# Probabilities times V in float32, two key blocks in the two column halves of the array

**Profile.** One profiled execution on the slowest core, in us unless ns is written; L12 is line 12 of the kernel. 1 busy time (PEld: TensorE's weight loads), 2 busy tenths in 40 slices (PEclk: granted clock), 3 DMA queues, 4 the chain that ended last, 5 costly groups with the idle time before them and its releaser, 6 DMA issues.

```text
span 3279.2 us, 62192 instructions
## 1 busy us (share of the span) xinstructions
PE 2923.6 (89%) x14736; PEld 1361.9 (42%) x14736; DVE 2325.6 (71%) x5560; ACT 2030.0 (62%) x3998; POOL 1497.7 (46%) x1369
## 2 busy tenths in 40 slices
PE   4899999999689989999998998999999898996776
PEld 1344444444234444444444444444444444442322
DVE  6643333443578879788897887988889788896664
ACT  4432222233368778777787877878778787785332
POOL 1111111011046556655565655666566565565452
PEclk9999999999789999999999999999999999998788
DMA  7111110111401120211202112021120202203553
GB/s 257 61 58 58 58 54 26 42 51 58 87 14 33 36 55 15 57 33 36 55 14 58 29 40 55 14 58 26 44 55 14 58 23 46 57 16 98 162 157 131
DMA packets 154728, 188.42 MB, mean 57 GB/s; under 512 B 75182, under 2 KB 99758, under 8 KB 151310
## 3 DMA queue, kind: packets, MB, share of 16 engines
q1 hardware_dynamic: 149470, 171.60, 19.1%
q10 hardware_dynamic: 4912, 12.87, 1.2%
HBM read 104.36 MB, written 79.95 MB: 56 GB/s over the span
## 4 chain that ended last, share of the span: by engine, by line
PE 50%; issue 11%; DVE 4%; DMA 3%; ACT 3%; POOL 2%; SPq 1%; DVEq 1%; ACTq 0%; POOLq 0%
PE out_ps L1113 23%; PE scores L1086 10%; PE search L932 6%; PE search L944 5%; DMA kd_sb<-kd_scratch 2%; ACT probs L1271 2%; POOL probs_low L1047 1%; PE search L949 1%; PE search L1161 1%; DVE probs_low L1201 1%; ACT excess L963 1%; PE search L951 1%; DVE row_max L979 1%; PE scores L1090 1%; DVE row_max L975 1%
## 5 line engine op out<-in xcount | busy, mean ns | idle before, releaser
L1047 POOL TENSOR_TENSOR probs_low<-probs 128x544 f16<-128x544 f32 (+14 forms) x1152 | 1318.6, 1153 | 915.4 <-ACT probs L1271 691.0
L1271 ACT ACTIVATE probs<-scores 128x512 f32<-128x512 f32 (+3 forms) x2304 | 1291.2, 574 | 400.8 <-PE scores L1086 287.4
L1201 DVE TENSOR_TENSOR probs_low<-probs 128x608 f16<-128x608 f32 (+5 forms) x1144 | 1113.5, 978 | 124.2 <-ACT probs L1271 85.5
L1113 PE MATMUL out_ps<-probs,v_sb 128*128 128x512 bf16 (+3 forms) x2304 | 868.3, 377 | 74.0 <-POOL probs_low L1047 46.8
L1086 PE MATMUL scores<-q_sb,k_sb 97*128 97x512 f16 (+3 forms) x2304 | 847.9, 369 | 34.7 <-issue 30.9
L1113 PE MATMUL out_ps<-probs_low,v_sb 128*128 128x512 f16 (+3 forms) x2304 | 843.7, 366 | 0.0
L975 DVE CUSTOM_DVE_ANT_0 excess<-excess,search 128x384 f32<-128x384 f32 (+3 forms) x1117 | 655.2, 592 | 105.8 <-PE search L944 61.2
L963 ACT ACTIVATE excess<-search 128x128 f32<-128x128 f32 (+2 forms) x1115 | 598.0, 537 | 106.1 <-PE search L932 90.6
L932 PE MATMUL search<-kd_sb,q_sb 96*128 96x128 f16 (+2 forms) x1115 | 390.6, 350 | 106.7 <-DMA kd_sb<-kd_scratch 60.0
L944 PE MATMUL search<-k_sb,q_sb 96*128 96x384 f16 (+3 forms) x1117 | 389.2, 348 | 8.6 <-ACT excess L963 3.6
L1113 PEld LDWEIGHTS out_ps<-probs,v_sb 128*128 128x128 bf16 x2304 | 227.5, 99 | 295.5 <-POOL probs_low L1047 61.9
(11 more groups left out here) (142 smaller groups left out, 2200.8 us busy)
## 6 DMA issues: line engine op xcount, KB each, us to landing
out_scratch<-out_sb SPq DMA_DIRECT2D x120, 256.0 KB
parts<-out_scratch SPq DMA_DIRECT2D x32, 768.0 KB
qk_scratch<-qk_part SPq DMA_DIRECT2D x128, 128.0 KB, 2.0
v_scratch<-v_parts SPq DMA_DIRECT2D x32, 512.0 KB, 2.6
v_sb<-v_scratch SPq DMA_DIRECT2D x16, 1024.0 KB, 11.5
q_sb<-qk_scratch SPq DMA_DIRECT2D x48, 256.0 KB, 4.4
k_sb<-qk_scratch SPq DMA_DIRECT2D x48, 256.0 KB, 6.2
x_sb<-in_x SPq DMA_DIRECT2D x8, 1024.0 KB, 14.7
```

The lines of the kernel that those rows point to most:

```text
L1047: nc.gpsimd.tensor_tensor(probs_low[:, n % NP_BUF, 0:width], probs[:, n % NP_BUF, 0:width], probs_high[:, n % NP_BUF, 0:width, 1], ALU.sub ...
L1113: mm = nc.tensor.matmul(out_ps[tile % 2][:, q0:QT], v_sb[s][:, j, :], rhs, start=(j == 0 and part == 0), stop=(j == TB * (i + 1) - 1 and p ...
L1201: nc.vector.tensor_tensor(probs_low[:, n % NP_BUF, split:total], probs[:, n % NP_BUF, split:total], probs_high[:, n % NP_BUF, split:total, 1],
L1271: nc.scalar.activation(probs[:, n % NP_BUF, col:col + width], scores[m % BANKS][:, 0:width], ACT.Exp, scale=EXP_SCALE).then_inc(exp_done, 1)
```

**Starting point.**

- time, median of 2 runs: 3277.67 us (3275.29 to 3280.05)
- span of the profiled execution: 3279.2 us (of the two times, 3280.05 us is the nearest)
- TensorE busy: 2923.6 us, 89%, 14736 products
- VectorE busy: 2325.6 us, 71%
- ScalarE busy: 2030.0 us, 62%
- GpSimd busy: 1497.7 us, 46%
- TensorE busy from 1200 to 1800 us: 551.10 of 600 us, at 0.97 of full clock
- the others there: VectorE 496.98, ScalarE 475.74, GpSimd 357.85 us
- from 3000 us to the end (279 us): TensorE 194.52 us, clock 0.82; GpSimd 118.87 us
- chain that ended last: TensorE 50%, issue 11%, VectorE 4%, DMA 3%, ScalarE 3%, GpSimd 2%

**Task.**

```python
xn = layernorm(x)
fused = xn @ W_attn.T                      # Q_std, K_std, V, Q_low, K_low
Qf, Kf = weighted (ws, wr) parts, per head, of width D = 32
probs = softmax(causal(Qf @ Kf.T / sqrt(D)))
attn = probs @ V                           # per head: 4096 x 4096 (causal) times 4096 x 32
ffn = down(silu(gate(xn)) * up(xn))        # weights rounded to float8
y = x + attn @ W_proj.T + ffn
```

**Patch.** V is kept in float32: 32 columns of values and 32 of ones, 64 columns per head and key block. The value product takes the float32 probabilities as they are. The first key block of a pair writes output partitions 0 to 63, the second 64 to 127, each with its own accumulation; where the second block of a head's first diagonal pair doesn't reach the first queries, a product with zeros clears its half first. The subtractions on GpSimd and VectorE and their semaphores go. Both products of a pair now stand together, behind the scores and the search of the slot. The two halves, outputs and sums alike, are added at the end (two loads of sums and an addition more per tile; two instead of three parts per output unit, one addition less). In the token phase V takes one ScalarE operation for two of ScalarE and two of VectorE.

```diff
-        v_parts = sb("v_parts", [P, 2, H, 4, D], BF16)
+        v_rows = sb("v_rows", [P, 2, H, 2, D], F32)
...
-                    nc.scalar.activation(v_parts[:, b % 2, :, 0, :], by_head(acc[b % 2][:, :]),
-                                         ACT.Copy, scale=factor[:, 1:2]).then_inc(high_ready, 1)
-                    act.wait_ge(v_left, t * TB + (b + 1))
-                    nc.scalar.activation(v_parts[:, b % 2, :, 1, :], by_head(v_rest[:, b % 2, :]),
-                                         ACT.Copy).then_inc(v_mid, 1)
+                    nc.scalar.activation(v_rows[:, b % 2, :, 0, :], by_head(acc[b % 2][:, :]),
+                                         ACT.Copy, scale=factor[:, 1:2]).then_inc(v_ready, 1)
...
-        v_sb = [sb(f"v_sb{k}", [P, NB, P], BF16) for k in (0, 1)]
+        v_sb = [sb(f"v_sb{k}", [P, NB, 2 * D], F32) for k in (0, 1)]
+        zeros = sb("zeros", [P, 2 * D], F32)
         probs = sb("probs", [P, NP_BUF, 2 * QT], F32)
-        probs_low = sb("probs_low", [P, NP_BUF, 2 * QT], F16)
...
-                nc.gpsimd.tensor_tensor(probs_low[:, n % NP_BUF, 0:width], probs[:, n % NP_BUF, 0:width],
-                                        probs_high[:, n % NP_BUF, 0:width, 1], ALU.subtract)\
-                    .then_inc(low_pool, 1)
...
+                bank, rows = out_ps[tile % 2], slice(2 * D * x, 2 * D * (x + 1))
                 if x == 0:
...
-                    pe.wait_ge(low_pool, it * NIT + (n + 1))
-                    if width_of(n) > split_of(n, last):
-                        pe.wait_ge(low_dve, it * NDVE + (dve_before(n, last) + 1))
-                for part in (0, 1):
-                    rhs = (probs_high[:, n % NP_BUF, col:col + width, 1] if part == 0
-                           else probs_low[:, n % NP_BUF, col:col + width])
-                    mm = nc.tensor.matmul(out_ps[tile % 2][:, q0:QT], v_sb[s][:, j, :], rhs,
-                                          start=(j == 0 and part == 0),
-                                          stop=(j == TB * (i + 1) - 1 and part == 1))
+                    pe.wait_ge(exp_done, it * (2 * NIT) + (2 * n + 2))
+                cleared = i == 0 and j == 1
+                if cleared:
+                    nc.tensor.matmul(bank[rows, :], zeros[:, :], probs[:, n % NP_BUF, 0:QT],
+                                     start=True, stop=False)
+                mm = nc.tensor.matmul(bank[rows, q0:QT], v_sb[s][:, j, :],
+                                      probs[:, n % NP_BUF, col:col + width],
+                                      start=(j == x and not cleared), stop=(j >= TB * (i + 1) - 2))
...
-                    if x < 2 and n >= PV_LAG:
+                if n >= PV_LAG:
+                    for x in (0, 1):
                         product_step(it, n - PV_LAG, x, last)
...
-                if total > split:
-                    dve.wait_ge(exp_done, it * (2 * NIT) + (2 * n + 2))
-                    dve.wait_ge(pv_done, it * NIT + (n + 1))
-                    nc.vector.tensor_tensor(probs_low[:, n % NP_BUF, split:total],
-                                            probs[:, n % NP_BUF, split:total],
-                                            probs_high[:, n % NP_BUF, split:total, 1],
-                                            ALU.subtract).then_inc(low_dve, 1)
```

More of the change, by code:

```diff
@@ L70, in token_phase @@
         kd_part = sb("kd_part", [P, 2, 2, QT // 2], F16)
-        v_rest = sb("v_rest", [P, 2, C], F32)
-        ffn_out = v_rest
+        ffn_out = sb("ffn_out", [P, 2, C], F32)
         gate = sb("gate", [P, 2, QT], F32)
@@ L131, in token_phase @@
         qk_low = sem("qk_low")
-        v_left = sem("v_left")
-        v_mid = sem("v_mid")
-        v_low = sem("v_low")
+        v_ready = sem("v_ready")
         qk_saved = [sem("qk_saved0"), sem("qk_saved1")]
@@ L191, in _ @@
                 for b in range(TB):
-                    sp.wait_ge(v_low, t * TB + (b + 1))
+                    sp.wait_ge(v_ready, t * TB + (b + 1))
                     sp.dma_start(scratch["v"][bass.ds(t * QT + b * P, P), :, :],
-                                 v_parts[:, b % 2, :, :, :].rearrange("p h k d -> p h (k d)"))\
+                                 v_rows[:, b % 2, :, :, :].rearrange("p h k d -> p h (k d)"))\
                         .then_inc(v_saved[b % 2], 16)
@@ L223, in _ @@
                     .then_inc(const_done, 1)
-            nc.gpsimd.memset(v_parts[:, :, :, 3, :], 1.0).then_inc(const_done, 1)
+            nc.gpsimd.memset(v_rows[:, :, :, 1, :], 1.0).then_inc(const_done, 1)
             pool.wait_ge(peak_ready, 1)
@@ L288, in tile @@
                     if n >= NQK + 2:
-                        pe.wait_ge(v_left, t * TB + (n - NQK - 1))
+                        pe.wait_ge(v_ready, t * TB + (n - NQK - 1))
                     elif n >= 2:
@@ L333, in tile @@
                     else:
-                        pe.wait_ge(v_left, t * TB + (b + 3))
+                        pe.wait_ge(v_ready, t * TB + (b + 3))
                     for i in range(IT):
@@ L521, in tile @@
                 for n in range(NQK):
-                    dve.wait_ge(high_ready, t * (NQK + TB) + (n + 1))
+                    dve.wait_ge(high_ready, t * NQK + (n + 1))
                     nc.vector.scalar_tensor_tensor(out=qk_part[:, n % 2, 1, :], in0=acc[n % 2][:, :],
@@ L530, in tile @@
                 for b in range(TB):
[L531 to L537, removed]
                     if not last and not first:
                         normalise(t + 1, b)
[L540 to L543, removed]
                 if first:
@@ L740 @@
 NP_BUF = 6
-PACE = 1.9
 LOADS = 9 * 16
@@ L770, in chunks_at @@
     return [c for c in range(NCHUNK) if CHUNK_SLOT[c] == slot]
[L773 to L793, removed]
 EARLY = H - 2
@@ L854, in attention_phase @@
         w_proj = sb("w_proj_sb", [P, 2, CC, C], F16)
-        late_sums = sb("late_sums", [P, 2, QT // LATE_SPREAD], F32)
+        late_sums = sb("late_sums", [P, 2, 2, QT // LATE_SPREAD], F32)
         w_peak = sb("w_peak", [P, 2], F32)
@@ L858, in attention_phase @@
         parts = sb("parts", [P, RING, 4, QT], F32)
-        early_sums = parts[0:EARLY * SPREAD, 0, 0, :]
+        early_sums = parts[0:EARLY * SPREAD, 0, 0:2, :]
         attn = excess
@@ L864, in attention_phase @@
         out_ps = [ctx.enter_context(nc.psum_tensor(f"out_ps{n}", [P, QT], F32)) for n in (0, 1)]
-        probs_high = probs[:, :, :].rearrange("p b q -> p (b q)").bitcast(BF16)\
-            .rearrange("p (b q two) -> p b q two", b=NP_BUF, two=2)
         filled = sem("filled")
@@ L873, in attention_phase @@
         exp_done = sem("exp_done")
-        low_pool = sem("low_pool")
-        low_dve = sem("low_dve")
         pv_done = sem("pv_done")
@@ L897, in attention_phase @@
         parts_added = sem("parts_added")
-        out_step = sem("out_step")
+        sums_added = sem("sums_added")
         attn_ready = sem("attn_ready")
@@ L1037, in _ @@
             nc.gpsimd.memset(row_max[:, :, :], MASKED).then_inc(filled, 1)
+            nc.gpsimd.memset(zeros[:, :], 0.0).then_inc(filled, 1)
             pool.wait_ge(peak_ready, 1)
@@ L1040, in _ @@
                                            bass.bass_isa.ReduceOp.max).then_inc(peak_all, 1)
[L1042 to L1046, removed]
-                nc.gpsimd.tensor_tensor(probs_low[:, n % NP_BUF, 0:width], probs[:, n % NP_BUF, 0:width],
-                                        probs_high[:, n % NP_BUF, 0:width, 1], ALU.subtract)\
-                    .then_inc(low_pool, 1)
[L1051 to L1055, removed]
             for slot in range(TAIL):
-                if slot < NPAIR:
-                    low_part(LAST_IT, NPAIR + slot, last=True)
                 for u in units_in(slot + 1):
@@ L1066, in _ @@
             pe.sem_inc(pv_done, NP_BUF)
-            pe.wait_ge(filled, 3)
+            pe.wait_ge(filled, 4)
             for c in range(NCHUNK):
@@ L1196, in slot @@
                 work = list(chunks_at(k)) if base else []
-                total, split = width_of(n), split_of(n, last)
-                if total > split:
-                    dve.wait_ge(exp_done, it * (2 * NIT) + (2 * n + 2))
-                    dve.wait_ge(pv_done, it * NIT + (n + 1))
-                    nc.vector.tensor_tensor(probs_low[:, n % NP_BUF, split:total],
-                                            probs[:, n % NP_BUF, split:total],
-                                            probs_high[:, n % NP_BUF, split:total, 1],
-                                            ALU.subtract).then_inc(low_dve, 1)
                 for c in work:
@@ L1215, in normalise @@
                 dve.wait_ge(parts_added, u + 1)
-                nc.vector.tensor_tensor(part[:, 0, :], part[:, 0, :], part[:, 2, :], ALU.add)\
-                    .then_inc(out_step, 1)
-                dve.wait_ge(out_step, u + 1)
                 if u >= 2:
@@ L1237, in _ @@
                 if n == tile_end(EARLY_TILE):
-                    dve.wait_ge(sums_in, 16)
```

(45 more changed lines are left out.)

**Forecast.** The prediction took TensorE to set the pace in attention. From 3278 us it added 28 (diagonal), 14 (zero products) and 46 (partition changes) and took off 125, about 3240 us, between 3120 and 3700.

**Effect.** The kernel now needs 7.7% more time.

The changed kernel took 3531.49 us (3528.89 to 3534.09), 1.077 times the time before (95% interval 1.0739 to 1.0802), 254 us more. Its profiled execution has a span of 3532.3 us.

The account below looks back on a forecast made before the run.

Parts of the forecast that it names:

- Changes of division: Attention, TensorE: changing the array's partition twice a pair costs 0.04 us, 1152 times, 46 us in all.
- its other side: Attention, TensorE: each partition change empties the array, 0.16 us twice a pair, +370 us, 3610 us; slower by over 2%: 0.43.
- Four passes: Attention value products: float32 assumed to take four passes, 4 x 0.22 = 0.88 us a pair if halves overlap, as before.
- The row that the prediction gave for it: Float32 transposes of 128 columns at 0.13 us each against 0.055, read as at least 2.4 times as dear per column.
- a gain of emptier engines: Attention: TensorE's 41.3 us wait for the search's reduction shrinks, as an emptier VectorE delivers sooner; part of the 125 us.
- 125 us given back: Both phases and tail: GpSimd and VectorE subtractions go, mostly off the path; with less other work, 125 us back.
- wider diagonal passes: Attention diagonal: the narrower block saves nothing any more, 512 column passes more per head tile, 128 tiles, 28 us.
- the zero products that clear a half: Attention diagonal: products with zeros cost 16 x 0.88, 14 us.

**Why the prediction was wrong.**

The main cause: the change makes TensorE go from undivided products (over the whole array) to divided ones (in its column halves) and back once per pair of key blocks, 1152 times, and each time that costs it about 0.2 us. Taking the division away, with the four float32 passes per pair kept (and the second block's product left out), gave 3310 us against 3531, 221 us of the 252 us between the changed kernel and the one before (3279 us in the runs beside the experiments). Adding a division to that kernel, by two tiny products of zeros in the column halves, gave 3542 us; the same two products undivided gave 3358 us, 185 us less.

The prediction said 3240 us, a little faster, within a range up to 3700; 3531 lies in the range and on the other side. Its own chances leaned that way (0.43 for slower, 0.32 for faster), its sum did not.

- **Changes of division, put at 0.04 us a pair, 46 us in all, with no row for it. This step failed.** In the changed kernel the divided products start 0.31 us behind a 512-column product, where undivided ones start after 0.22, and the next undivided product comes 1.01 us behind them, where it comes 0.86 us behind an undivided float32 product: 0.24 us a pair (medians of 608 groups). Behind shorter products it is 0.19 us, as there the undivided float32 product takes 0.91 us itself. In all TensorE was busy 254 us less without the division (3203.7 and 2950.1 us, the products with zeros among it), 0.22 us a pair, over five times the term; the kernel's time fell by 221 us, as TensorE's idle time rose by 28. With bfloat16 operands in the same column halves the gaps are alike (0.09 and 0.14 us over the 0.22), so they are not float32's. The prediction had the mechanism only as its other side, 0.32 us a pair on top of the sum, 3610 us. That is the right kind, half as dear again, and it lies within 80 us of the measured time partly by luck: the sum under it gave too much back and left out the order. The Trainium skill says under "TensorEngine Tiling (Array Packing)", Key Properties: "Changing tiling mode (not just tile) drains the TensorE". The trace agrees in that each change costs time, 0.19 to 0.24 us for a way in and out; that it is a drain no run shows by itself.
- **Four passes, 0.88 us a pair when the halves overlap. Held.** An undivided float32 product of 512 columns is followed after 0.86 us; in the changed kernel the two blocks' records begin together, and both blocks are done in 1.08 us, not in twice 0.86. The Trainium skill, "FP8 and Floating Point Precision", TensorE Precision Notes, counts four passes for float32; by 4 x 0.22 us the trace agrees. The row that the prediction gave for it was misread: eight float32 transposes span 1.04 us with the tail of the last, but the next product starts 0.87 us behind the first of them, so one takes 0.11 us, twice the 0.055 and not 2.4 times. The four passes came from the assumption, not from that row.
- **The new place of the products, missing from the sum.** Moved behind the search in the kernel before, with nothing else changed, the value products cost 47 us (3326 against 3279). The search then waits for ScalarE's `excess` (81.9 us in that run) instead of VectorE's reduction (41.3 us before, 12.0 then). The prediction counted this last wait as a gain of emptier engines; most of it goes by the order alone, and a larger one, for ScalarE, comes in its place.
- **125 us given back by the vanished subtractions. Too high.** From the kernel before with the products moved (3326 us) to the one with a single undivided float32 product (3310 us) the subtractions, the extra work on V and an addition of the tail go, and 28 us of wider diagonal passes come, by the prediction's sum, which no run tested: 16 us net, so by estimate some 44 us given back. The 1318.6 us of GpSimd's subtractions and the 1090 us less of VectorE were mostly off the path, as the prediction said, and it should have priced them so.

As steps from measured kernels: 3279 before; +47 the order; -16 float32 in place of the split, undivided; +221 the column halves (the zero products that clear a half, 14 us by the prediction's sum, among them); 3531. Against the forecast's sum that is 161 us more for the halves (221 for 46 + 14), 47 us for the order, and 81 us less given back.

Halving the changes of division, by issuing two pairs' products together, gave nothing: 3540 us. By the distances between products TensorE saved some 138 us, but its busy time fell by 76 us only and its idle time rose by 82. It waited longer for ScalarE (93.0 and 45.3 us, in the changed kernel 77.2 and 12.6) and for VectorE's row maxima (22 us, before that under 3), as the trace shows for a kernel that makes no scores for 1.87 us at a stretch. So what the changes of division cost isn't got back by an edit that makes the other engines late.

What stays open: how the 0.19 to 0.24 us divide between the array running empty and the weights of the next product not being loaded ahead; no run separated them.

**What to carry to other kernels.**

Two half-width products in the two column halves stream as fast as one full-width product, but count how often the kernel goes in and out of the halves: here 0.19 to 0.24 us each time, about what a 512-column product takes. Keeping divided products together saves TensorE that time; whether the kernel gets it depends on the engines that wait for the products put off, and here two pairs together gained nothing. Compare gaps only where the same kind of product stands ahead. And work taken from engines that the end doesn't wait for is worth nearer to what the waits for them say (18.5 us for GpSimd's here) than to what they were busy (1318.6 us).

**What the runs showed of the hardware.**

- After a change of division a product's weights are loaded when the product starts, not while the one before still runs. The weight loads of the changed kernel around the group at 1909.60 us: start us, us, instruction.

```profile
1909.60 0.20 PEld L1050 LDWEIGHTS out_ps<-probs,v_sb 128*64 128x64 f32 x4 [0.42 <-issue]
1910.61 0.10 PEld L1023 LDWEIGHTS scores<-q_sb,k_sb 97*128 97x128 f16 x1 [0.81 <-ACT probs L1204]
1910.62 0.10 PEld L884 LDWEIGHTS search<-kd_sb,q_sb 96*128 96x128 f16 x1
1910.84 0.10 PEld L1023 LDWEIGHTS scores<-q_sb,k_sb 97*128 97x128 f16 x1
```

  The score product at 1910.62 us has its weights from 1910.61 on; the search product that starts at 1910.84 had them from 1910.62, 0.22 us ahead.
- A float32 product of 512 columns leaves two records, 0.43 us from one to the next over the full array, the time of two passes at 0.22 us. In the column halves it is 0.48 us for the first records behind a change, and 0.43 us from then on. Of the eight records of the two pairs issued together, two start at 1509.17 us, two at 1509.65, two at 1510.08 and the last two at 1510.51. The weight loads there, for all eight records:

```profile
1509.17 0.20 PEld L1050 LDWEIGHTS out_ps<-probs,v_sb 128*64 128x64 f32 x4 [0.23 <-ACT probs L1206]
1509.66 0.14 PEld L1050 LDWEIGHTS out_ps<-probs,v_sb 128*64 128x64 f32 x2 [0.29 <-ACT probs L1206]
1510.09 0.14 PEld L1050 LDWEIGHTS out_ps<-probs,v_sb 128*64 128x64 f32 x2 [0.29 <-issue]
```

  The last load starts at 1510.09 us, 0.42 us ahead of the last two records: within a divided row weights are loaded ahead. The 0.48 us is not of the halves alone. Where a shorter product stands ahead, the two records of an undivided float32 product are 0.48 us apart too (median of 350 groups; 0.43 us in 673 behind a 512-column product).
- With bfloat16 column halves, in one run, the granted clock was 0.868 on average, against 0.958 to 0.967 for the float32 kernels, with TensorE busy for 86% of the span against 88 to 91%. From 1500 to 1506.1 us it was 1.00, and from 1506.5 to 1519 us 0.50, the lower level of 1.2 GHz: 512-column products 0.43 us apart. Just before, the search had waited for ScalarE twice (0.46 and 0.45 us). That the waits brought the clock down was not tested.
